# A two-layer CIN kernel: 30 coefficient tiles for 31, three diagonal buffers, and moves as rectangles

### Which function is being tuned?

```python
# inputs: r_inputs (512, 26, 32), W1 (128, 26, 26), b1 (128), W2 (128, 128, 26), b2 (128)
def _cin_layer(x_prev, x0, W, b):
    return jnp.einsum('bik,bjk,hij->bhk', x_prev, x0, W) + b[None, :, None]
x1 = _cin_layer(inputs, inputs, W1, b1)
x2 = _cin_layer(x1, inputs, W2, b2)
res = jnp.concatenate([x1, x2], axis=1)
return jnp.sum(res, axis=-1)            # (512, 256)
```

### What does the change do?

- The free partitions of the tiles are filled: the low tiles hold 120 rows and take the first 8 of the 49 pairs inside the high half, and the high tiles hold 126 rows and take the last 2. The other 39 pairs make 507 inner rows for 637, in 4 tiles for 5. GpSimd forms the sums of the filled rows first and signals `fill_ready`, which the transposes wait for.
- Inner rows are ordered pair by pair, the 13 third fields of a pair behind each other, where they were ordered by third field. So a move reads several pairs with all their thirds as a rectangle and writes it row by row: 10 moves for 17. GpSimd writes the sums of the inner rows with a step of 13 elements.
- `move_high` and `move_low` get a second DMA each, for the filled rows. The nine cross moves into `second` become one, its rows reordered likewise.
- In chunk 1 SyncE issues the first 5 inner moves and GpSimd the other 5.
- x_diag has three buffers; the third is zeroed by GpSimd, and SyncE loads a block's fields when the block three earlier is done.
- The batches of tiles end in (26, 29), (29, 30) for (26, 28), (28, 30), (30, 31), and `APART` is 10 for 11.

```diff
-LOW_K, HIGH_K = LOW_MOVED + AA, HIGH_MOVED + BB
-INNER = 5
+LOW_PLACE, HIGH_PLACE = LOW_MOVED + AA, HIGH_MOVED + BB
+INNER = 4
 AABB = AA + BB
+FIRST, LAST = 128 - LOW_PLACE, 128 - HIGH_PLACE
+REST = AABB - FIRST - LAST
+A_FILL, A_REST = cut(A_PIECES, 0, FIRST), cut(A_PIECES, FIRST, AA)
+B_REST, B_FILL = cut(B_PIECES, 0, BB - LAST), cut(B_PIECES, BB - LAST, BB)
-INNER_ROWS = AABB * HALF
-ROWS = [HIGH_K] * HALF + [LOW_K] * HALF + [128] * (INNER - 1) + [INNER_ROWS - 128 * (INNER - 1)]
+INNER_ROWS = REST * HALF
+ROWS = [128] * S_INNER + [128] * (INNER - 1) + [INNER_ROWS - 128 * (INNER - 1)]
...
-           (26, 28), (28, 30), (30, 31)]
-APART = 11
+           (26, 29), (29, 30)]
+DIAGS = 3
+APART = 10
...
         def move_high(queue, c):
-            queue.dma_start(moments[c][HIGH_MOVED:HIGH_K, MC:MC + HALF, :],
+            queue.dma_start(moments[c][HIGH_MOVED:HIGH_PLACE, MC:MC + HALF, :],
                             moments[c][AA:AA + BB, 0:HALF, :]).then_inc(moved_high[c], 16)
+            queue.dma_start(moments[c][HIGH_PLACE:, MC:MC + HALF, :],
+                            moments[c][1 + AABB - LAST:1 + AABB, MC + HALF:MC + M, :]).then_inc(moved_high[c], 16)
 
         def move_low(queue, c):
...
+            queue.dma_start(moments[c][LOW_PLACE:, HALF:M, :],
+                            moments[c][1:1 + FIRST, MC + HALF:MC + M, :]).then_inc(moved_low[c], 16)
 
         INNER_MOVES = []
-        for third in range(HALF):
-            at, end = AABB * third, AABB * (third + 1)
-            while at < end:
-                stop = min(end, (at // 128 + 1) * 128)
-                INNER_MOVES.append((third, at - AABB * third, at, stop - at))
-                at = stop
+        at = 0
+        while at < INNER_ROWS:
+            stop = min(INNER_ROWS, (at // 128 + 1) * 128)
+            pair, third = FIRST + at // HALF, at % HALF
+            pairs, thirds = (stop - at) // HALF, HALF
+            if third or not pairs:
+                pairs, thirds = 1, min(HALF - third, stop - at)
+            INNER_MOVES.append((pair, pairs, third, thirds, at))
+            at += pairs * thirds
 
-        def move_inner(queue, c):
-            high = MC + HALF
-            for third, row, at, n in INNER_MOVES:
-                queue.dma_start(inner[c][at % 128:at % 128 + n, at // 128, :],
-                                moments[c][1 + row:1 + row + n, high + third, :]).then_inc(moved_inner[c], 16)
+        def move_inner(queue, c, m0, m1, moved):
+            for pair, pairs, third, thirds, at in INNER_MOVES[m0:m1]:
+                source = moments[c][1 + pair:1 + pair + pairs, MC + HALF + third:MC + HALF + third + thirds, :]
+                queue.dma_start(inner[c][at % 128:at % 128 + pairs * thirds, at // 128, :], source
+                                ).then_inc(moved, 16)
 
         def move_cross(queue, c):
...
-            for i in range(9):
-                queue.dma_start(second[c][HALF * i:HALF * (i + 1), :],
-                                alone[:, MC + 4 + i, :]).then_inc(moved_cross[c], 16)
+            queue.dma_start(second[c][0:9 * HALF, :],
+                            alone[:, MC + 4:MC + 13, :]).then_inc(moved_cross[c], 16)
...
+            sp.wait_ge(diag_zeroed, 3)
             for t in range(2, BLOCKS):
-                sp.wait_ge(filled, BLOCK_FILL[t - 2] + FILLS)
+                sp.wait_ge(filled, BLOCK_FILL[max(t - DIAGS, 0)] + FILLS)
                 load_diag(sp, t, 0, GB, diag_loaded[t])
...
-            move_inner(sp, 1)
+            move_inner(sp, 1, 0, HALF_MOVES, moved_inner[1])
...
+            fold(nc.gpsimd, FILL_AA, H, A_FILL, HALF, high_y, 1, NB, high_aa)
+            fold(nc.gpsimd, FILL_BB, H, B_FILL, HALF + NA, high_y, NB, 1, high_bb).then_inc(fill_folded, 1)
...
+            own(nc.gpsimd, FILL_AA, H, high_aa[:, :, 0:FIRST])
+            own(nc.gpsimd, FILL_BB, H, high_bb, BB - LAST).then_inc(fill_ready, 1)
...
-            fold(nc.gpsimd, INNER_AA, AABB, A_PIECES, HALF, high_y, 1, NB, high_aa)
-            fold(nc.gpsimd, INNER_BB, AABB, B_PIECES, HALF + NA, high_y, NB, 1, high_bb).then_inc(inner_folded, 1)
+            fold(nc.gpsimd, INNER_AA, 1, A_REST, HALF, high_y, 1, NB, high_aa, HALF)
+            fold(nc.gpsimd, INNER_BB, 1, B_REST, HALF + NA, high_y, NB, 1, high_bb, HALF).then_inc(inner_folded, 1)
...
             pool.wait_ge(kept, END_FILL)
+            move_inner(pool, 1, HALF_MOVES, len(INNER_MOVES), moved_inner_rest)
             move_cross(pool, 1)
...
+            pe.wait_ge(fill_ready, 1)
             pe.wait_ge(sums_ready, 1)
...
                 if u0 == 0:
-                    act.wait_ge(moved_high[c], 16)
+                    act.wait_ge(moved_high[c], 32)
                 if u0 == S_LOW:
-                    act.wait_ge(moved_low[c], 16)
+                    act.wait_ge(moved_low[c], 32)
                 if u0 == S_INNER:
-                    act.wait_ge(moved_inner[c], 16 * len(INNER_MOVES))
+                    act.wait_ge(moved_inner[c], 16 * (HALF_MOVES if c else len(INNER_MOVES)))
+                    if c:
+                        act.wait_ge(moved_inner_rest, 16 * (len(INNER_MOVES) - HALF_MOVES))
```

More of the change, by code:

```diff
@@ L49, with cut @@
 B_PIECES = [(0, 6, 0, 0), (6, 5, 0, 1), (11, 1, 5, 0), (12, 4, 0, 2), (16, 2, 4, 0), (18, 3, 0, 3)]
+def cut(pieces, row0, row1):
+    out = []
+    for row, n, p, q in pieces:
+        a, b = max(row, row0), min(row + n, row1)
+        if a < b:
+            out.append((a, b - a, p + a - row, q + a - row))
+    return out
 LOW_MOVED, HIGH_MOVED = LOW_ROWS, HIGH_ROWS
-LOW_K, HIGH_K = LOW_MOVED + AA, HIGH_MOVED + BB
-INNER = 5
+LOW_PLACE, HIGH_PLACE = LOW_MOVED + AA, HIGH_MOVED + BB
+INNER = 4
 AABB = AA + BB
+FIRST, LAST = 128 - LOW_PLACE, 128 - HIGH_PLACE
+REST = AABB - FIRST - LAST
+A_FILL, A_REST = cut(A_PIECES, 0, FIRST), cut(A_PIECES, FIRST, AA)
+B_REST, B_FILL = cut(B_PIECES, 0, BB - LAST), cut(B_PIECES, BB - LAST, BB)
 S_LOW, S_INNER = HALF, 2 * HALF
 SLOTS = S_INNER + INNER
-INNER_ROWS = AABB * HALF
-ROWS = [HIGH_K] * HALF + [LOW_K] * HALF + [128] * (INNER - 1) + [INNER_ROWS - 128 * (INNER - 1)]
+INNER_ROWS = REST * HALF
+ROWS = [128] * S_INNER + [128] * (INNER - 1) + [INNER_ROWS - 128 * (INNER - 1)]
 CHUNK = BATCH // 2
@@ L160, in build @@
             pass
-        x_diag = [sb(f"x_diag{slot}", [128, TB, GB, MC]) for slot in range(2)]
+        x_diag = [sb(f"x_diag{slot}", [128, TB, GB, MC]) for slot in range(DIAGS)]
         u_raw = sb("u_raw", [128, 6, H])
@@ L190, in build @@
         placed = sem("placed")
+        fill_folded = sem("fill_folded")
+        fill_ready = sem("fill_ready")
         inner_folded = sem("inner_folded")
@@ L196, in build @@
         moved_inner = [sem(f"moved_inner{c}") for c in range(CHUNKS)]
+        moved_inner_rest = sem("moved_inner_rest")
         moved_cross = [sem(f"moved_cross{c}") for c in range(CHUNKS)]
@@ L231, in w, with sums, fold @@
             return bass.AP(tensor=d, offset=j * DW + column, ap=[[M * DW, 128]] + dims)
-        def sums(at, step, count, row, n):
-            return bass.AP(tensor=s, offset=at + row, ap=[[SLOTS * H, 128], [step, count], [1, n]])
-        def fold(engine, at, step, pieces, j0, x_at, third_step, field_step, base):
+        def sums(at, step, count, row, n, row_step=1):
+            return bass.AP(tensor=s, offset=at + row * row_step, ap=[[SLOTS * H, 128], [step, count], [row_step, n]])
+        def fold(engine, at, step, pieces, j0, x_at, third_step, field_step, base, row_step=1):
             count = base.shape[1]
@@ L241, in fold @@
                 dims = [[third_step, count], [DW + field_step, n]]
-                out = sums(at, step, count, row, n)
+                out = sums(at, step, count, row, n, row_step)
                 one = w(j0 + q, x_at + p * field_step, dims)
@@ L255, in fold_rect, with own @@
             return nc.vector.tensor_tensor(out, one, two, ALU.add)
-        def own(engine, at, step, base, row=0):
-            out = sums(at, step, base.shape[1], row, base.shape[2] - row)
+        def own(engine, at, step, base, row=0, row_step=1):
+            out = sums(at, step, base.shape[1], row, base.shape[2] - row, row_step)
             return engine.tensor_tensor(out, out, base[:, :, row:], ALU.add)
@@ L267, in build @@
         high_bb = d[:, HALF:HALF + NA, high_at + 1 + AA:high_at + 1 + AABB]
-        INNER_AA, INNER_BB = S_INNER * H + NA * AABB, S_INNER * H + AA
+        INNER_AA, INNER_BB = S_INNER * H + NA - FIRST * HALF, S_INNER * H + (AA - FIRST) * HALF
+        FILL_AA, FILL_BB = (S_LOW + NA) * H + LOW_PLACE, HIGH_PLACE - (BB - LAST)
         def move_high(queue, c):
-            queue.dma_start(moments[c][HIGH_MOVED:HIGH_K, MC:MC + HALF, :],
+            queue.dma_start(moments[c][HIGH_MOVED:HIGH_PLACE, MC:MC + HALF, :],
@@ L273, in move_high @@
                             moments[c][AA:AA + BB, 0:HALF, :]).then_inc(moved_high[c], 16)
+            queue.dma_start(moments[c][HIGH_PLACE:, MC:MC + HALF, :],
```

(50 more changed lines are left out.)

### Where does the old version spend its time?

One profiled execution on the slowest core, in us unless ns is written; L12 is line 12 of the kernel. 1 busy time (PEld: TensorE's weight loads), 2 busy tenths in 40 slices (PEclk: granted clock), 3 DMA queues, 4 the chain that ended last, 5 costly groups with the idle time before them and its releaser, 6 DMA issues.

```text
span 93.6 us, 3136 instructions
## 1 busy us (share of the span) xinstructions
PE 89.9 (96%) x1295; PEld 86.1 (92%) x1295; DVE 75.1 (80%) x186; ACT 66.9 (71%) x137; POOL 33.8 (36%) x72
## 2 busy tenths in 40 slices
PE   5999999999999999999999999999999999999980
PEld 5999999999999999999999999999988889888870
DVE  1698979999999999999999919602599959996630
ACT  3216879999995766789676686678999669980630
POOL 6000000000994993029999994000069800000000
PEclk9999999999999999999999999999999999999998
DMA  1999997350000003519967834000019543122211
GB/s 48 285 259 375 399 346 198 94 148 0 11 0 0 0 7 94 134 46 200 198 122 198 182 125 116 7 0 7 0 39 174 76 103 81 49 66 93 74 56 56
DMA packets 6730, 10.45 MB, mean 112 GB/s; under 512 B 1898, under 2 KB 4975, under 8 KB 6618
## 3 DMA queue, kind: packets, MB, share of 16 engines
q1 hardware_dynamic: 4908, 8.15, 30.8%
q0 software_dynamic: 1344, 1.65, 8.2%
q10 hardware_dynamic: 464, 0.44, 1.8%
HBM read 6.76 MB, written 0.52 MB: 78 GB/s over the span
## 4 chain that ended last, share of the span: by engine, by line
PE 96%; DVE 1%; issue 0%; DVEq 0%
PE ps L551 48%; PE ps L634 14%; PE ps L637 7%; PE ps L585 5%; PE ps L586 4%; PE ps L587 4%; PE ps L537 4%; PE ps L600 4%; PE ps L615 3%; PE ps L643 1%; PE ps L642 1%; PE ps L641 1%; DVE res L518 0%; DVE still L419 0%; DVEq L517 0%
## 5 line engine op out<-in xcount | busy, mean ns | idle before, releaser
L551 PEld LDWEIGHTS ps<-x_diag,prods 64*92 64x92 f32 (+1 forms) x1024 | 44.9, 163 | 0.6 <-issue 0.4
L551 PE MATMUL ps<-x_diag,prods 64*92 64x54 f32 (+1 forms) x1024 | 45.3, 246 | 0.0
L669 ACT ACTIVATE moments<-ps 105x432 f32<-105x432 f32 (+1 forms) x64 | 30.9, 526 | 16.0 <-PE ps L551 16.0
L527 DVE TENSOR_TENSOR value<-moments,value 126x768 fp32r<-126x768 f32 (+3 forms) x20 | 15.9, 846 | 6.8 <-ACT value L708 6.8
L634 PE MATMUL ps<-value,coef_hi 126*128 126x512 f32 (+2 forms) x56 | 20.1, 402 | 0.0
L708 ACT ACTIVATE value<-moments 126x768 fp32r<-126x768 f32 (+3 forms) x20 | 14.2, 760 | 0.6 <-PE ps L637 0.6
L415 DVE TENSOR_TENSOR prods<-x_ring 128x672 f32<-128x672 f32 (+1 forms) x17 | 13.7, 808 | 0.0
L408 DVE TENSOR_TENSOR prods<-x_ring 128x448 f32<-128x448 f32 (+1 forms) x17 | 10.0, 589 | 4.3 <-DMA x_ring<-x_ext 4.3
L634 PEld LDWEIGHTS ps<-value,coef_hi 126*128 126x128 f32 (+2 forms) x56 | 10.5, 188 | 2.4
L685 ACT ACTIVATE d<-ps 128x352 f32<-128x352 f32 x26 | 10.4, 506 | 0.1
L300 POOL DMA_DIRECT2D second<-moments x18 | 9.1, 515 | 0.0
(11 more groups left out here) (63 smaller groups left out, 106.8 us busy)
## 6 DMA issues: line engine op xcount, KB each, us to landing
x_ring<-x_ext SPq DMA_DIRECT2D x7, 288.0 KB, 4.3
x_diag<-x_cols SPq DMA_DIRECT2D x24, 54.0 KB, 2.1
w_raw<-w_t SPq DMA_DIRECT2D x1, 896.0 KB, 9.7
w_raw<-w_t SPq DMA_DIRECT2D x1, 768.0 KB, 7.4
out_t<-res SPq DMA_DIRECT2D x4, 128.0 KB, 1.8
inner<-moments POOLq DMA_DIRECT2D x9, 49.0 KB, 4.2
inner<-moments SPq DMA_DIRECT2D x9, 49.0 KB
u_raw<-w_t SPq DMA_DIRECT2D x1, 384.0 KB, 7.5
```

Of the source, the lines that this page charges most:

```text
L527: nc.vector.tensor_tensor(place[:, :, 1, :], values(c, u0, u1), place[:, :, 0, :].bitcast(F32), ALU.subtract).then_inc(value_lo_ready, 1)
L551: last = nc.tensor.matmul(bank(n + r)[0:out_rows, i * WIDTH:(i + 1) * WIDTH], prods[t % SLOTS_OF_PRODS][rows, g, columns], x_diag[t % 2][r ...
L669: nc.scalar.activation(moments[t // 4][0:rows, MC * half:MC * (half + 1), b0:b0 + NB_BANK], bank(n)[0:rows, 0:PER_BANK * WIDTH].rearrange( ...
```

### How long did it take before?

| what | value |
|---|---|
| median of 3 runs | 96.06 us (95.27 to 96.14) |
| the profiled execution's own time | 95.4 us |
| its span, mean granted TensorE clock | 93.6 us, 0.996 |
| TensorE matmul busy | 89.9 us, 96% of the span, 1295 instructions |
| TensorE weight load busy | 86.1 us, 92% |
| VectorE, ScalarE, GpSimd busy | 75.1, 66.9, 33.8 us |

### What did the forecast say?

TensorE was taken to bound the whole kernel, with 96% of the chain. One tile's 0.81 us off 96.06 gives 95.25; leaning slightly lower, the forecast was 95.2 us, range 94.4 to 95.9.

### What happened to the run time?

The edit saved 1.2% of the run time.

The changed kernel took 95.05 us (median of 6 runs), the kernel before 96.19 us in the same comparison: ratio 0.9879, interval 0.9831 to 0.9928, so 1.2% faster. Timed again in more rounds it took 95.53 us against 96.21 us, ratio 0.9928, interval 0.9890 to 0.9966. Both kernels have single executions near 107 us, the kernel before also one at 110.48 us with a mean granted clock of 0.872, and the ratios leave out every execution more than 1.5% above the fastest of its kernel.

What follows compares the result with a forecast made beforehand.

Steps and rivals of the forecast that it cites:

- 0.81 had been forecast: Transposes and contraction on TensorE: one of 31 tiles removed saves 0.114 + 2 x 0.35 = 0.81 us, all on the path.
- Leaning below 95.25 us: Whole kernel: 96.06 - 0.81 gives 95.25 us, lowered to 95.2 because the profiled execution before was at 95.4.
- filling tiles to 128 rows adds nothing: High and low tiles on TensorE: filled rows add no columns to a matmul, so nothing was counted.
- GpSimd's sums: Sums before the transposes: more and strided sums stay off the path, with 4 to 7 us of room.
- The inner moves: Chunk 1's inner rows: ScalarE's wait for them stops no TensorE work today, so landing earlier gains nothing more.
- SyncE's cost: Chunk 1's five inner issues on SyncE: 15.05 x 5/17 = 4.4 us, or about 6 us if rows set the cost.
- The third diagonal buffer: Loads of x_diag: the third slot takes away waits of SyncE alone; no gain was counted.
- The way to the other side: Chunk 1's first split: added high rows land 2.5 us late, TensorE idles 1.5 us, 96.8 us; slower by over 1%: 0.09.

### Why was the prediction right, and where it was not?

**The main cause.** The kernel became faster because TensorE, which in the profiled execution before the change waited only once, 1.1 us at its start, transposes and contracts 30 tiles and no longer 31. In the first pair of profiles the transposes fell from 3.53 to 3.42 us and the contraction with the first layer from 24.57 to 23.88 us, 0.80 us together; 0.81 had been forecast. With that one tile's TensorE work put back and all else as changed, the kernel took 96.19 us against 96.42 before the change, ratio 0.9986 with 1.000 in its interval, and both stretches were back at 3.54 and 24.58 us. It is the stretches that single out the tile, and not the times alone: with the tile left out but all ten inner moves of chunk 1 issued by SyncE, the kernel also took 96.17 us, ratio 0.9984 (0.9942 to 1.0026), while the two stretches stayed short, at 3.42 and 23.91 us. In that execution 0.42 us went to blocks that lie ahead of the edit; whether sharing the issue is needed for the gain in others is not shown.

**The size.** 0.81 of 96.2 us is a ratio of 0.9916. Two timings gave 0.9879 (0.9831 to 0.9928) and 0.9928 (0.9890 to 0.9966), which both hold it. That the forecast of 95.2 us came within 0.15 us of the first median, 95.05, is partly luck, as the second was 95.53. The first lies beyond 1% faster, which had a chance of 0.33, the second within 1%, which had 0.58. The 1.2% of the first looks like more than the tile, but TensorE reaches the W2 product anywhere from 16.31 to 17.65 us in eight profiled executions of these kernels, whether changed or not, and that scatter is larger than the whole effect. Leaning below 95.25 us because of one execution at 95.4 rested on that scatter and not on the kernel.

**Full tiles cost no more.** That filling tiles to 128 rows adds nothing was right: the 512-column matmul took 399 ns in the mean with 128 rows, and had taken 402 with 126 and 396 with 120 in the kernel before.

**GpSimd's sums.** The sums of the filled and the inner rows were forecast to stay off the path, with 4 to 7 us of room, and did: they ended at 38.58 us, the transposes began at 41.12 and TensorE did not wait. The work became longer, so the room to the start of the transposes fell from 4.45 to 2.54 us.

**The inner moves.** That ScalarE's wait for them could go without gain was right: in the kernel before, with their issue alone shared between SyncE and GpSimd, the wait of 2.8 us went and the ratio was 1.0008. SyncE's cost was sized at 4.4 to 6 us for five issues, by their number or by their rows, and took 6.12. That does not settle which of the two sets it: nine of the old, smaller moves also took 1.20 us each when GpSimd issued the other eight beside them and 0.89 when SyncE issued all 17, while the rectangles took 1.14 each when SyncE issued all ten. What the sum left out is that SyncE's two issues of the low moves took 2.11 and 1.75 us beside GpSimd's rectangles, where one had taken 0.80; with no rectangles beside them they took 1.28 and 0.65. So the tightest spot moved to the low rows. The forecast had put all moves off the path, and there it missed by a little: ScalarE waited for the low rows 0.71 us in the first profiled execution of the changed kernel, which TensorE did not feel, and 1.31 us in the second, where TensorE's weight load then waited 0.2 us and the saving of both stretches came to 0.58 us instead of 0.80.

**The third diagonal buffer: the step that failed.** The prediction said that it "likewise takes away waits of SyncE alone". But it is what lets the rectangles go out as soon as chunk 0's moments are there. With two buffers and all else as changed the kernel took 111.72 us: SyncE's four loads for block 6 fell among GpSimd's rectangles, were issued in 3.59 us and landed at 59.13, TensorE stood 2.7 us, and the granted clock was 0.50, the 1.2 GHz level, from 60 to 85 us. With two buffers and the rectangles held until the last block's fields were there, the four issues took 1.91 us, the granted clock stayed at 1.00 and the kernel took 96.71 us, no faster than before the change (ratio 1.0030). With the old moves two buffers had sufficed in the traced executions, with 2.01 and 1.71 us for the same four issues. One of 31 timed executions of the kernel before took 110.48 us at a mean granted clock of 0.872, though, much like the executions with two buffers and rectangles (0.861 to 0.89); it was not traced, so whether the old kernel now and then meets the same late load stays open. The changed kernel loads block 7 in that place (3.50 us for the four), which TensorE needs one block later, so the slow load is hidden. The page "TensorE: Matmul & The Clock Gate" of the Trainium skill, section "Why this matters for your kernels", advises against long idle stretches between bursts of matmuls, since the clock falls. The trace of the run at 111.72 us agrees on the fall, with 0.50 behind a stand of 2.7 us, which is shorter than the page warns of.

**The way to the other side.** High rows that land late and stop TensorE were named as the strongest way to a slower kernel. In the changed kernel that did not come about; it was the low rows that held TensorE up, by 0.2 us, in one of its two profiled executions. It did come about, by 0.4 us of TensorE, in the run with two buffers and held rectangles, where the high rows landed at 78.19 us. The larger danger was the load of block 6, by a mechanism that the forecast had left out: there 2.7 us for which TensorE stood cost some 15.

### What carries over to other kernels?

When one engine holds 96% of the chain, price a change by the instructions that it removes there, at the durations of their rows: three rows gave 0.81 us here, and the traces showed 0.80 and, where late rows took a part back, 0.58. Then ask of every part that only "takes away waits" what would happen without it beside the rest of the change: a buffer that the old kernel could do without may be what covers a load that the new traffic slows. Compare traces from a common event on the critical engine onward, since the start of an execution can scatter by more than the effect.

### What did the runs show of the hardware?

- A short stand of TensorE was dear: with two buffers and rectangles, TensorE stood 2.7 us before block 6, the granted clock was 0.50 in every stretch from 60 to 85 us, though TensorE was busy throughout, and 0.95 from 85 to 90. A stand of 2.7 us cost some 15.
- The cost of issuing a DMA on SyncE depended on what GpSimd's queue moved: four loads of 54 KB took 1.70 us to issue with little traffic beside them (at 34.77 us of the kernel before), 1.71 and 2.01 us beside the old moves, 1.91 with the rectangles held back, and 3.24 to 3.96 us beside the rectangles in five profiled executions. The median time to landing was 2.3 us with the rectangles held and 5.2 in the changed kernel. The page "DMA: Bandwidth & Descriptors" of the Trainium skill, section "Queues, rings and completion order", says that each DMA engine takes turns between the queues that have work, a packet at a time; the longer landing agrees with that.
- The rectangles are fewer and larger packets, and each takes longer. GpSimd's queue in the page of the kernel before (packets, MB, share of 16 engines' span):

```profile
q0 software_dynamic: 1344, 1.65, 8.2%
```

and in that of the kernel after:

```profile
q0 software_dynamic: 1184, 1.91, 12.5%
```

  That is 0.082 x 16 x 93.6 / 1344 = 0.091 us a packet before and 0.125 x 16 x 93.5 / 1184 = 0.158 us after. A packet grew from 1.23 to 1.61 KB by the same lines, 1.3 times as much for 1.7 times the time. With 17 old moves and 8 more of them on that queue, the copy of the kernel before with shared issue had 0.087 us a packet (1600 packets, 9.2% of 94.8 us), so more traffic of the old form did not do it; what in the rectangles does was not separated.
- The start scatters without a change of the recorded clock: TensorE's first 20 matmuls took 3.97 us in the profiled execution of the kernel before and 4.58 in that of the kernel after, and 4.64 in the copy of the kernel before with shared issue, with the granted clock at 1.00 in all three.
